# One straight program per engine for eight batches, in place of rounds and barriers

## The chip, the cores and the metric

The kernel runs on one core of one Trainium2 chip. The core has five engines with a queue each: TensorE (PE: matmuls, transposes and their weight loads), VectorE (DVE), ScalarE (ACT), GpSimd (POOL) and SyncE (SP, which here only issues DMAs). Each engine executes its own instructions in the order in which they were written; engines wait for each other on semaphores. The metric is the time of one execution on the device, in microseconds (us).

## The reference

For each of 8 batches of 750 tokens of width 192:

```python
scores = x @ w + b                                  # keep the 525 best tokens of 750, in order of score
h  = take(x, top_k(scores, 525))
n  = layernorm(h);  q, k, v = n @ Wq, n @ Wk, n @ Wv          # 12 heads of 16
qp = exp(q' proj - |q|^2/2 - max) + eps;  kp = exp(k' proj - |k|^2/2 - max_all) + eps
h  = h + ((qp @ (kp.T @ v)) / (qp @ sum(kp))) @ Wo            # first half: linear attention
u  = layernorm(h);  probs = softmax(u @ w_router.T)           # 4 experts, each keeps its best 262 tokens
y  = layernorm(u) * gamma1 + beta1, masked by the experts that chose the token
mlp, q, k, v = split(y @ w1.T + b1)
a  = softmax(q k.T / 4) v                                     # second half: full attention, 525 x 525 x 12
out = h + u + gate * ([gelu(mlp), a] @ w2.T + b2)
```

Query and key of both halves are kept to float32 precision by splitting each into three bfloat16 parts (high, middle, low) and stacking the products that matter on the contraction axis: 7 blocks of 16 rows (`BLOCKS`, `PART_A`, `PART_B`), plus 3 rows for a shift that is subtracted before the exponential.

## The kernel before, in words

**Choosing tokens.** A block of its own comes first (lines 214 to 378). For all eight batches ACT's queue loads `xs`, DVE forms scores (line 291), SP writes them out and reads them back as a row broadcast to all partitions (lines 263 and 268), DVE counts for each token how many beat it (line 305), and POOL scatters the tokens by rank with 6 indirect DMAs per batch (line 374) into `sorted_x` in HBM. A barrier of all engines ends the block.

**Rounds.** Then `one_round(c, a, b, d)` is called ten times (lines 1348 to 1354; five of the calls are one body in a hardware loop). A round works on up to three batches: the second half ("pass B") of batch b, the first half ("pass A") of batch a = b + 1, and load and first layernorm ("pass C") of batch c = b + 2; it also stores batch d = b - 1. Each round is an `nc.Block` and ends with `nc.all_engine_barrier`. Within it `weave` merges the passes of each engine into one order by due times in slots (`AT`, `EARLY`, `PRE`, `ATT`). Slots fix only the order in which an engine's instructions are written; nothing waits for a slot.

**Pass B of a round.** DVE ranks the router's probabilities: 20 operations at line 1268, then `chosen`, `gate` and the masked `ym` (lines 1273 to 1285). PE transposes `ym` to `yT` (line 641) and projects Q0, Q1, K0, K1 (line 651), V, V4 (line 661) and the hidden features g0 to g5 (line 651). ACT, DVE and POOL split Q and K into three parts (lines 1000, 1294, 1003, 1084), in `left_b` and `part_b`, which lie in the buffers `gT_w` and `pT`. SP writes each part to HBM (`away`, line 530) and reads it back seven times over as blocks of 16 partitions into `sa` and `sk` (`back`, line 539). A part is read back as soon as that part is written. This trip is called the stack below. Then 93 steps (`NS + OFF + PV_LAG + 1`): `first` (two score matmuls, line 799, whose maxima DVE takes, line 1302), 29 steps later `second` (scores again with the shift, line 824, exponential on ACT, line 1014), and every fourth step `weigh` (16 matmuls, line 838). At the end NdT (transposes, line 669), the division, AT, and z0 to z4 (lines 895 and 898), whose results DVE scales into `z` (lines 1324, 1328). `z` and `aTb` lie in the buffer `sa`, so the next batch's `sa` can't be read in before the result is stored.

**Pass A.** PE transposes `xn`, projects q, k, v (lines 641, 651, 661) and sums squares (line 700); q and k make the same trip into `pq` and `pk`; features mq, mk (line 676) for the maxima, a shift that goes through POOL and a DMA (lines 1053, 724, 568), features fk and fq with the exponential, ctx, nd, ndT, aT, wo; then DVE's second and third layernorm, router (line 1224), softmax, and SP's broadcast of the probabilities into `fk_nd` (lines 572, 575).

In slots of the round before: xT to v at 0.5 to 2.5, yT at 6, mq at 12 to 17, the first step at 18, mk at 21 to 24, g4 and g5 at 20 and 23, fk from 34, `second` from 47, prob at 99, NdT from 111, z after it.

## Time and profile before

| | |
|---|---|
| median of 3 runs | 1913.67 us (1904.64 to 1925.94) |
| the profiled execution | 1923.42 us |
| its span | 1921.7 us, mean granted TensorE clock 0.781 |
| PE, DVE busy | 1386.2 us (72%), 990.5 us (52%) |
| ACT, POOL busy | 607.6 us (32%), 413.7 us (22%) |
| DMA queue of SP | 45188 packets, 89.46 MB, 22.8% of 16 engines' span |

A share of busy time is a mean over stages with different limits. What a change is worth has to be read stage by stage, from what each stage waits for last. The chain of waits that ended last is spread over many lines (none has more than 1% of the span), so the profile is read below by windows of one round and by the order of instructions at its seams. A granted clock of 1.0 is 2.4 GHz, 0.5 is 1.2 GHz.

### The profile page before, as it was taken

To read this page: it belongs to the slowest core of one execution; us is meant where nothing else is said; L and a number is where in the kernel's file an instruction comes from. 1 tells how busy PE (TensorE), PEld (TensorE's weight loads), DVE (VectorE), ACT (ScalarE), POOL (GpSimd) and SP (SyncE) were. 2 spreads that over 40 slices of the span, in tenths; PEclk is the share of its full clock that TensorE was granted. 3 is DMA by queue.
4 is the path that set the end of the run, shared out by engine and by line. 5 is a ranking of instruction groups with operands and counts; after the bars stand their busy time and mean duration, and the time that the engine had idled before them with its cause. 6 is when DMAs were issued, how large, how long until landed. Compare 5 with 4: busy or idle time off the path is not lost. (4 is left out here: it accounts for less than half of the span.)

```text
span 1921.7 us, 25786 instructions
## 1 busy us (share of the span) xinstructions
PE 1386.2 (72%) x9552; PEld 944.8 (49%) x9552; DVE 990.5 (52%) x3125; ACT 607.6 (32%) x1513; POOL 413.7 (22%) x281
## 2 busy tenths in 40 slices
PE   0006438698878976898869877897779876985697
PEld 0005326455655564655645566455555555554445
DVE  3742055456636652655546653666355654665271
ACT  0002203155214613253315522352315431450243
POOL 3751422031204021311203110401212120410000
PEclk9997558579775987599757977598858976796689
DMA  2625017201440018001620136001900153000500
GB/s 115 162 75 93 2 35 130 41 2 29 100 86 3 10 42 164 3 1 28 136 53 2 28 71 116 3 10 38 157 15 1 28 119 68 2 20 10 84 1 10
DMA packets 51229, 100.62 MB, mean 52 GB/s; under 512 B 15098, under 2 KB 37415, under 8 KB 50256
## 3 DMA queue, kind: packets, MB, share of 16 engines
q1 hardware_dynamic: 45188, 89.46, 22.8%
q0 software_dynamic: 4608, 4.66, 0.9%
q10 hardware_dynamic: 1300, 4.70, 0.6%
q8 instruction: 86, 1.41, 0.3%
q14 instruction: 47, 0.39, 0.1%
HBM read 70.50 MB, written 27.32 MB: 51 GB/s over the span
## 5 line engine op out<-in xcount | busy, mean ns | idle before, releaser
L1302 DVE TENSOR_REDUCE mxh<-ps 105x1 f32<-105x263 f32 x960 | 357.3, 423 | 311.8 <-PE ps L799 305.4
L799 PE MATMUL ps<-sk,sa 112*105 112x263 bf16 x960 | 296.8, 393 | 110.5 <-DMA sk<-part_d 86.8
L1014 ACT ACTIVATE pT<-ps 105x263 f32<-105x263 f32 x960 | 306.5, 397 | 191.8 <-PE ps L824 189.2
L799 PEld LDWEIGHTS ps<-sk,sa 112*105 112x105 bf16 x960 | 136.4, 161 | 253.0 <-issue 126.4
L824 PE MATMUL ps<-sa,sk 115*105 115x263 bf16 x960 | 229.4, 313 | 12.5 <-ACT pT L1014 6.8
L651 PE MATMUL ps<-yT_nd,w_s 96*128 96x263 f32 (+3 forms) x640 | 200.6, 477 | 7.6 <-issue 3.7
L641 PE MATMUL ps<-ident,xn 105*96 105x105 f32 x160 | 27.0, 329 | 213.1 <-PEq L1346 179.1
L824 PEld LDWEIGHTS ps<-sa,sk 115*105 115x105 bf16 x960 | 123.0, 136 | 89.8 <-ACT pT L1014 79.3
L651 PEld LDWEIGHTS ps<-yT_nd,w_s 96*128 96x128 f32 (+3 forms) x640 | 140.0, 226 | 50.0 <-issue 18.5
L838 PE MATMUL ps<-pT,va 105*32 105x263 f32 x1920 | 139.0, 409 | 5.2 <-ACT pT L1014 5.2
L1168 DVE TENSOR_REDUCE top<-ps 105x12 f32<-105x768 f32 x80 | 76.4, 955 | 122.2 <-PE ps L676 120.5
L1268 DVE SCALAR_TENSOR_TENSOR unread<-fk_nd,prob,tie 105x525 bf16<-105x525 f32 x160 | 119.3, 809 | 21.4 <-issue 17.2
L641 PEld LDWEIGHTS ps<-ident,xn 105*96 105x96 f32 x160 | 20.8, 165 | 220.3 <-issue 210.1
L1041 POOL TENSOR_TENSOR rstd<-var_e,neg_half 105x5 f32<-105x5 f32 x24 | 28.9, 1203 | 437.1 <-DVE var_e L1135 437.0
L676 PE MATMUL ps<-proj_k,pk 112*105 112x64 bf16 (+1 forms) x960 | 98.7, 275 | 33.5 <-DMA pk<-sh_row 29.9
L676 PEld LDWEIGHTS ps<-proj_k,pk 112*105 112x105 bf16 (+1 forms) x960 | 99.6, 209 | 44.3 <-DMA pk<-sh_row 32.1
L1058 POOL TENSOR_SCALAR fk_nd<-fk_nd 105x768 f32<-105x768 f32 x40 | 85.5, 2137 | 120.1 <-ACT fk_nd L915 119.2
L895 PE MATMUL ps<-w2h_s,gT_w 128*105 128x192 f32 x480 | 96.0, 355 | 8.5 <-ACT sa L915 8.5
L915 ACT ACTIVATE gT_w<-ps 128x526 f32<-128x526 f32 x48 | 27.8, 609 | 213.9 <-PE ps L651 213.8
L895 PEld LDWEIGHTS ps<-w2h_s,gT_w 128*105 128x105 f32 x480 | 87.3, 190 | 11.3 <-ACT sa L915 9.9
L915 ACT ACTIVATE fk_nd<-ps 105x768 f32<-105x768 f32 (+1 forms) x64 | 47.0, 735 | 134.4 <-PE ps L676 107.7
L915 ACT ACTIVATE xT<-ps 96x840 f32<-96x840 f32 (+1 forms) x32 | 18.5, 602 | 206.3 <-PE ps L641 206.3
(158 smaller groups left out, 1819.5 us busy)
## 6 DMA issues: line engine op xcount, KB each, us to landing
pq<-part_d SPq DMA_DIRECT2D x56, 197.2 KB, 6.1
pk<-part_d SPq DMA_DIRECT2D x56, 197.2 KB, 7.2
sa<-part_d SPq DMA_DIRECT2D x56, 197.2 KB, 5.8
sk<-part_d SPq DMA_DIRECT2D x56, 197.2 KB, 6.1
part_d<-work SPq DMA_DIRECT2D x48, 197.2 KB, 5.8
fk_nd<-prob_row SPq DMA_DIRECT2D x8, 861.3 KB, 5.2
part_d<-gT_w SPq DMA_DIRECT2D x24, 197.2 KB, 5.2
part_d<-pT SPq DMA_DIRECT2D x24, 197.2 KB, 7.4
```

The source lines that it names most:

```text
L651: ins = pe.matmul(ps[0:m, k + i, 0:W2C], w[0:kk, g, c0:c0 + m], src[0:kk, g, W2C * i:W2C * (i + 1)], start=(g == 0), stop=(g == 1))
L676: ins = pe.matmul(ps[0:TP, k + h // 8, M * (h % 8):M * (h % 8 + 1)], src[0:depth, h, cols(t)], proj_k[0:depth, :], start=True, stop=True)
L799: pe.matmul(ps[0:TP, a_bank["s1", item], 0:n], sa[0:SK, h, cols(t)], sk[0:SK, h, W2C * half:W2C * half + n], start=True, stop=True).then_i ...
L824: pe.matmul(ps[0:TP, a_bank["s2", 2 * i + half], 0:W2C], sk[:, h, cols(t)], sa[:, h, W2C * half:W2C * (half + 1)], start=True, stop=True). ...
L838: ins = pe.matmul(ps[32 * j:32 * (j + 1), PV_BANK + half, 0:W2C], va[:, t, GH * g + j, :], pT[:, n % 2, j, W2C * half:W2C * (half + 1)], s ...
L895: pe.matmul(ps[0:TP, k, 0:C], gT[:, f, cols(t)], w2h_s[:, f, :], start=(f == 0), stop=False)
L915: takes(act.activation(dst, src, func, scale=scale), name)
L1014: act.activation(pT[:, n % 2, i % GH, W2C * half:W2C * (half + 1)], ps[0:TP, a_bank["s2", 2 * i + half], 0:W2C], ACT.Exp, scale=DH ** -0.5 ...
L1058: pool.tensor_scalar(fk[:, t, :], fk[:, t, :], 1e-4, None, ALU.add).then_inc(q["eps_k"], 1)
L1168: takes(dve.tensor_reduce(top[:, i, t, :], wide(f"{pre}{t}").rearrange("p (h m) -> p h m", m=M), AX.X, ALU.max), f"{pre}{t}")
L1268: go(dve.scalar_tensor_tensor(out=place().bitcast(BF16)[:, 0:K], in0=prow[:, e, :], scalar=prob[:, e, t:t + 1], in1=tie[:, t, :], op0=ALU. ...
L1302: dve.tensor_reduce(mxh[:, h, t, half:half + 1], ps[0:TP, a_bank["s1", item], 0:W2C - half], AX.X, ALU.max).then_inc(q["s1_free"], 1)
```

## The change

The ten rounds, the hardware loop, the block for choosing tokens and all barriers between them go. There is one `nc.Block`; each engine has one straight program in which all batches are woven by due time `PERIOD * b + AT[slot]` with `PERIOD = 140`. Semaphores count on over all batches. The core of the diff:

```diff
-PART_A = (0, 0, 0, 1, 1, 1, 2)
-PART_B = (0, 1, 2, 0, 1, 2, 0)
+PART_A = (0, 1, 2, 0, 1, 0, 1)
+PART_B = (1, 2, 0, 2, 0, 0, 1)
+ROWS_A = (0, 1, 2)
+ROWS_B = (0, 1, 2, 0)
+READS_A = ((0, 3, 0), (3, 2, 0), (5, 2, 0))
+READS_B = ((0, 3, 1), (3, 2, 2), (5, 2, 0))
+PERIOD = 140
+SELECT, SELECT_EACH = -45, 18
+AT = {"xn_load": -16, "ln1": -12, "xn": -9, "xT": 0, "xT4": 0.8, "q0": 1.6, "q1": 3.4, "k0": 5.2, "k1": 7, "v": 8.8,
+      "v4": 10.8, "ssT": 11.6, "ss": 13, "top": 30, "shift": 35, "ctx": 57, "ctxT": 59.5, "nd0": 62, "nd1": 64.5,
+      "nd2": 67, "aT": 74.5, "aT4": 75.5, "load": 40, "wo": 77, "wo4": 79.5, "ln2": 80.5, "u": 84.5, "ln3": 88,
+      "router": 91.5, "prob": 101, "y": 101.1, "exps": 103.5, "ranks": 110, "yT": 129, "yT4": 130, "Q0": 131,
+      "Q1": 132.8, "K0": 134.6, "K1": 136.4, "V": 138.4, "V4": 140.4}
+AT.update({f"mq{t}": 18 + 1.1 * t for t in range(TT)})
+AT.update({f"mk{t}": 24.5 + 1.1 * t for t in range(TT)})
+AT.update({name: 154 + 2 * f for f, name in enumerate(HIDDEN)})
+SCORES, STEP = PERIOD + 30, 0.8
+TAIL = SCORES + STEP * (NS + OFF + PV_LAG + 1) + 1
+AT.update({f"NdT{t}": TAIL + 0.9 * t for t in range(TT)})
+AT.update({f"z{t}": TAIL + 8.5 + 2.7 * t for t in range(TT)})
...
-            nc.all_engine_barrier(sems_to_clear=range(once[0].num, once[-1].num + 1))
...
+                def away(b, i, part, signal, count, slot):
+                    sp.wait_ge(q[signal], count)
+                    if b:
+                        sp.wait_ge(q[f"stack{i}"], 16 * READS * b)
+                    for r, k in enumerate(part_rows[i]):
+                        if k == part:
+                            sp.dma_start(part_d[i][:, DH * r:DH * (r + 1), :].rearrange("g d (h c) -> (d h) g c", c=KP),
+                                         split[i][:, part, :, :]).then_inc(away_sem[i], 16)
+                def back(b, i):
+                    sp.wait_ge(away_sem[i], 16 * len(part_rows[i]) * (b + 1))
+                    for r, m, lo in part_reads[i]:
+                        sp.dma_start((pq, pk, sa, sk)[i][DH * r:DH * (r + m), :, :].rearrange(
+                            "p (g h) c -> p g (h c)", g=2),
+                            part_d[i][:, DH * lo:DH * (lo + m), :].rearrange("g p c -> p g c")).then_inc(
+                            q[f"stack{i}"], 16)
...
+                    for i, pre in ((2, "Q"), (3, "K")):
+                        yield on(b, AT[f"{pre}1"] + 1.5)
+                        away(b, i, 0, "hi_b", 4 * b + 2 * (i - 1), 0)
+                        yield on(b, AT[f"{pre}1"] + 3.5)
+                        away(b, i, 1, "mid_b", 4 * b + 2 * (i - 1), 0)
+                        yield on(b, AT[f"{pre}1"] + 6.5 + i - 2)
+                        away(b, i, 2, "lo_b", 4 * b + 2 * (i - 1), 0)
+                        if b:
+                            sp.wait_ge(q["s2_ready"], SECOND * b)
+                            sp.wait_ge(q["stored"], 16 * b)
...
+                weave([weights()] + [select(b) for b in range(B)]
+                      + [p(b) for b in range(B) for p in (first_half, second_half)])
...
+                            if name == "Q0":
+                                if b:
+                                    filled(act, b - 1, f"z{TT - 1}")
+                                    act.wait_ge(q["p_used"], TT * NG * b)
...
             nc.all_engine_barrier(sems_to_clear=every)
-
-        one_round(0, None, None)
-        one_round(1, 0, None)
-        one_round(2, 1, 0)
-        with nc.Fori(2, B - 1) as b:
-            one_round(b + 1, b, b - 1, b - 2)
-        one_round(None, B - 1, B - 2, B - 3)
-        one_round(None, None, B - 1, B - 2, last=True)
```

In words, what else it holds:

- **Choosing tokens** is now batch by batch: `select(b)` is due at slot -45 + 18 b (load, scores, row, ranks, six scatters), so batch 0 is chosen first and batches 1 to 7 in between the first half of batch 0. Its buffers lie inside `sa`, `va` and `gT_w`; the first read into `sa` waits until all is scattered. The weights' loads and preparation are woven in too.
- **Order.** Relative to a batch's own slot 0 (its xT), the attention steps of the batch before it are due at 30 to 104, their NdT to z4 at 105.4 to 124.7, the batch's router ranks (now in pass A) at 110 to 124.3, `ym` after them, `yT` at 129, its Q to V4 at 131 to 140.4, the next batch's xT to ss at 140 to 153, g0 to g5 at 154 to 164, the next batch's mq at 158 and mk at 164.5, the first step at 170. So yT, Q, K, V now come ahead of the next batch's xT to v, and all g and mk ahead of the steps.
- **Stacks.** For each, three parts are written (four for K, 13 writes a batch for 12), and all reads wait for all writes of that stack; then three reads of 48, 32 and 32 partitions in place of seven of 16. Batch b's reads into `sa` also wait for batch b - 1's last `second` and its store.
- **PSUM.** `begin` gives each job the pair of banks that was claimed longest ago among those allowed to it; most of pass A may use two pairs, where it mostly had one.
- **Residual.** h + u is formed by POOL in place, written to `base_d` and loaded again late in pass B, in place of a copy at the start of a round.

## Rows read from the trace of the kernel before

**Rows 1.** Windows: core 0 with its columns; choosing tokens, first half of batch 0.

```profile
core 0: us, PE busy (x) PEld busy (x) DVE busy (x) ACT busy (x) POOL busy (x), PEclk, DMA share, GB/s
0.00:131.00 131.00, 0.00 (x0) 0.00 (x0) 67.96 (x218) 5.46 (x17) 78.93 (x69) 1.00 0.42 125
...
147.00:284.00 137.00, 66.32 (x487) 48.98 (x488) 38.38 (x134) 21.80 (x39) 33.34 (x22) 0.59 0.22 43
```

**Rows 2.** One line's instructions: the last operation before yT, once per batch.

```profile
L1285 DVE COPY ym<-chosen x8: 162/164/165, 308.8 to 1766.4; 105x5 f32<-105x5 f32 x8
```

**Rows 3.** Windows of one steady round: seam, projections, wait, first steps, later steps.

```profile
702.00:728.50 26.50, 18.46 (x78) 12.73 (x78) 19.84 (x58) 9.30 (x18) 8.77 (x5) 0.71 0.44 100
728.50:756.50 28.00, 26.97 (x159) 21.43 (x159) 7.50 (x9) 10.50 (x21) 4.72 (x4) 0.85 0.96 173
756.50:767.40 10.90, 0.01 (x1) 0.00 (x0) 0.00 (x0) 0.61 (x1) 0.00 (x0) 0.71 0.75 136
767.40:826.00 58.60, 50.33 (x277) 33.80 (x277) 34.07 (x93) 15.62 (x30) 20.36 (x12) 0.50 0.01 2
826.00:888.80 62.80, 56.71 (x577) 32.00 (x576) 40.41 (x153) 38.09 (x116) 6.61 (x4) 1.00 0.03 9
```

**Rows 4.** Timeline of PE: NdT, last z, round's start, yT, first step, next NdT.

```profile
677.52 2.40 PE L669 MATMUL ps<-ident,yT_nd 128*105 128x128 f32 x15 [0.73 <-ACT yT_nd L986]
...
698.69 0.81 PE L898 MATMUL ps<-w2a_s,sa 96*105 96x192 f32 x4
705.89 1.99 PE L641 MATMUL ps<-ident,xn 105*96 105x105 f32 x10 [6.38 <-issue]
...
728.52 1.63 PE L641 MATMUL ps<-ident,ym 105*96 105x105 f32 x8 [1.21 <-DVE ym L1285]
...
767.44 0.65 PE L799 MATMUL ps<-sk,sa 112*105 112x263 bf16 x2 [10.93 <-DMA sk<-part_d]
...
888.85 2.40 PE L669 MATMUL ps<-ident,yT_nd 128*105 128x128 f32 x15 [0.73 <-ACT yT_nd L986]
```

**Rows 5.** Timeline of PE, same round: two g, one g, one mk, first fk.

```profile
747.50 3.81 PE L651 MATMUL ps<-yT_nd,w_s 96*128 96x263 f32 x16
...
769.98 3.71 PE L651 MATMUL ps<-yT_nd,w_s 96*128 96x263 f32 x8
773.49 1.25 PE L676 MATMUL ps<-proj_k,pk 112*105 112x64 bf16 x12
...
797.20 1.29 PE L676 MATMUL ps<-proj_k,pk 115*105 115x64 bf16 x12 [3.28 <-DMA pk<-sh_row]
```

**Rows 6.** Timeline of DVE: z's add and bands, last of 20 router ranks.

```profile
688.75 0.36 DVE L1324 TENSOR_TENSOR sa<-ps,b_s 105x192 f32<-105x192 f32 x1 [5.89 <-PE ps L898]
689.15 0.81 DVE L1328 SCALAR_TENSOR_TENSOR sa<-sa,gate,base_b 105x24 f32<-105x24 f32 x4
...
724.11 0.76 DVE L1268 SCALAR_TENSOR_TENSOR unread<-fk_nd,prob,tie 105x525 bf16<-105x525 f32 x1
```

**Rows 7.** Timeline of SP: probabilities' broadcast, first writes of pass B's stack.

```profile
676.51 0.33 SPq L575 DMA_DIRECT2D fk_nd<-prob_row  x1
...
739.42 1.40 SPq L530 DMA_DIRECT2D part_d<-gT_w  x2
```

**Rows 8.** DMA issues: out<-in, count, KB each, median us to landing.

```profile
fk_nd<-prob_row SPq DMA_DIRECT2D x8, 861.3 KB, 5.2
...
part_d<-pT SPq DMA_DIRECT2D x24, 197.2 KB, 7.4
```

**Rows 9.** Timeline, start of the run: first scatter on POOL, first transpose on PE.

```profile
44.02 1.52 POOL L374 DMA_INDIRECT sorted_x<-xs,target  x1 [28.60 <-issue]
...
147.49 1.96 PE L641 MATMUL ps<-ident,xn 105*96 105x105 f32 x10 [147.49 <-PEq L1346]
```

**Rows 10.** Timeline of PE, last round (no pass A): first step and NdT.

```profile
1805.23 0.65 PE L799 MATMUL ps<-sk,sa 112*105 112x263 bf16 x2 [14.50 <-DMA sk<-part_d]
...
1895.74 1.23 PE L669 MATMUL ps<-ident,yT_nd 128*105 128x128 f32 x9 [0.73 <-ACT yT_nd L986]
```

More of the change, by code:

```diff
@@ L419, in tower @@
         chosen = sb("chosen", [TP, E, TT])
[L420 removed]
+        gates = [sb(f"gate{i}", [TP, E, TT]) for i in range(2)]
         h1, at, y, aT = tok, xn, ym[:, :, 0:C], xT
@@ new lines, in tower @@
+        tie_s = gT_w[0:SP_P, 0:SP_T * N // 2].bitcast(BF16).rearrange("p (t n) -> p t n", t=SP_T)
+        row = [gT_w[0:SP_P, SP_T * N // 2:SP_T * N // 2 + N], sa_w[0:SP_P, 2 * X:2 * X + N]]
+        above = va_w[0:SP_P, X:X + N // 2].bitcast(BF16)
+        prod = va_w[0:SP_P, X + N // 2:X + N // 2 + C]
+        tw = va_w[0:SP_P, X + N // 2 + C:X + N // 2 + 2 * C]
+        tb = sb("tb", [SP_P, 1])
+        score = sb("score", [SP_P, 2, SP_T])
+        score_b = sb("score_b", [SP_P, 2, SP_T])
+        rank = sb("rank", [SP_P, 2, SP_T])
@@ L465, in tower @@
-        a_bank, a_before = attention_banks()
-        def bank_free(pe, key):
-            if key is not None:
-                pe.wait_ge(q[key[0] + "_free"], key[1] + 1)
-        def filled(eng, name):
-            eng.wait_ge(ready[jobs[name][0]], jobs[name][1])
-        def taken(eng, name):
-            eng.wait_ge(free[jobs[name][0]], jobs[name][1])
-        def taken_all(eng, some):
+        ready = [sem(f"q_ps_ready{i}") for i in range(4)]
+        free = [sem(f"q_ps_free{i}") for i in range(4)]
@@ L481, in taken_all, with bank, filled, taken @@
+        jobs, of_pair = {}, [0] * 4
+        held, came = [None] * 8, [-1] * 8
+        a_bank = {}
+        def bank(b, name):
+            return 2 * jobs[b, name][0]
+        def filled(eng, b, name):
+            eng.wait_ge(ready[jobs[b, name][0]], jobs[b, name][1])
+        def taken(eng, b, name):
+            eng.wait_ge(free[jobs[b, name][0]], jobs[b, name][1])
+        def taken_all(eng, b, some):
             for name in some:
-                taken(eng, name)
-        def takes(ins, name):
-            ins.then_inc(free[jobs[name][0]], 1)
+                taken(eng, b, name)
@@ new lines, in second @@
+                def second(b, i):
+                    h, t = GH * (i // 20) + i % GH, i % 20 // GH
+                    if i % 20 == 0:
+                        pe.wait_ge(q["neg_in"], 16 * NPART * (NG * b + i // 20 + 1))
+                    for half in range(2):
+                        k = claim_item("s2", second_banks(i + OFF))
+                        pe.matmul(ps[0:TP, k, 0:W2C], sk[:, h, cols(t)], sa[:, h, W2C * half:W2C * (half + 1)],
+                                  start=True, stop=True).then_inc(q["s2_ready"], 1)
@@ new lines, in hidden @@
+                def hidden(b):
+                    for f, name in enumerate(HIDDEN):
+                        yield on(b, name)
+                        if f == 0:
+                            act.wait_ge(away_sem[2], 16 * len(part_rows[2]) * (b + 1))
+                            act.wait_ge(q["lo_b"], 4 * (b + 1))
+                        out_of(b, name, split2(gT[:, f, :]), halves(b, name, 128), ACT.Gelu)
+                weave([weights()] + [p(b) for b in range(B) for p in (first_half, second_half, hidden)])
```

1948 lines of the change are left out of this document (980 added, 968 removed), and 6 rows, old and new, of the table AT.

## The prediction

> **What bounds the kernel now.** I read three views: windows over stages, one line's instructions for the pace of the rounds, and the timeline at the seams of one steady round.
>
> The last operation ahead of yT runs at 308.8 us for batch 0 and at 1766.4 for batch 7, so a batch takes (1766.4 - 308.8) / 7 = 208.2 us [rows 2]. The run is 308.8 of start, 7 x 208.2 = 1457.6, and 155.3 of end up to the span of 1921.7. In the start, choosing tokens takes 131 us with PE idle, DVE busy for 68 and POOL for 79; then the first half of batch 0 runs alone, PE busy 66 of 137 us [rows 1]. PE starts at 147.5 [rows 9].
>
> No engine fills a round. Going by PE [rows 4], with times of one round:
> - P, yT to first step, 728.5 to 767.4: 38.9 us. It ends with 10.9 us in which PE does nothing and waits for `sk`, while the DMA engines are 75 to 96% busy [rows 3].
> - S, steps, 767.4 to 888.9: 121.4 us, PE busy 107 of them; its first 58.6 us run at the granted clock 0.5, that is 1.2 GHz, the rest at 1.0 [rows 3].
> - T, NdT to the last z, 677.5 to 699.5: 22.0 us.
> - R, last z to yT, 699.5 to 728.5: 29.0 us: the barrier (PE idle 6.4), 20 router ranks of 0.76 on DVE, `chosen` and `ym`. PE does pass A's xT to v meanwhile, 18.5 us busy [rows 3, 4, 6].
>
> The four add up to 211.3, the distance from one NdT to the next (677.5 to 888.9). The mean period is 208.2, so I use only differences of pieces.
>
> What matters is that P, S, T are one chain that comes back on itself: `gT_w` and `pT` hold Q's and K's parts until z has been read, `sa` holds the result until it is stored. The change keeps these buffers single, so P, S and T of successive batches still can't overlap. Only R, the start and the waits within the pieces are open to it.
>
> **The change, part by part.**
>
> R and T. The barrier goes, and the ranks run on DVE during T. They can start when the broadcast lands: issued at 676.5 [rows 7], landing 5.2 later [rows 8], that is 4.2 after NdT's start at 677.5. Then 20 ranks at a pace of about 0.69 (0.76 each, slightly overlapped; the 20 take some 13.7) [rows 6], four of the five z's between them (0.36 + 0.81 = 1.2 each, 4.7 in all) [rows 6], some 1.5 of waiting for the first z, and 3.7 from the last rank to yT (724.9, the end of the last, to 728.5) [rows 4, 6]: 27.8 us from NdT to yT, in place of 22.0 + 29.0 = 51.0. PE ends its z at 22.0, so it idles about 6 there. Saved: 23. Bounds: 22 (ranks wholly hidden) and 34 (the broadcast 6 later).
>
> P. PE's part of it grows: xT to v move from R to behind V. PE was busy 18.5 + 27.0 = 45.4 us between the last z and the first step [rows 3]; g4, g5 come in at 1.9 each (two took 3.81 at the high clock) [rows 5] and five mk at about 0.75 each at that clock (half of 1.25 and a little) [rows 5]: 53 us. The DMAs: 28 block reads and now 13 writes of 197.2 KB [rows 8], 8085 KB in all, since the next batch's pq and pk must land before mk, and mk stands ahead of the first step. Before, SP wrote pass B's first part 10.9 us after yT (739.4) [rows 4, 7]. At the rate of the DMA windows, 173 falling to 136 GB/s, say 160 [rows 3], 8085 KB take 50.5 us; at the rate of the broadcast, 861.3 KB in 5.2 us less about 2 of latency (an estimate: 270 KB/us) [rows 8], 30 us. Reads of 48 and 32 partitions lie between blocks of 16 and that broadcast to 105; against them stands that reads now wait for all three writes, four times. I take 42: 10.9 + 42 + 5 for the mk behind it = 58 us, 19 more than 38.9. Bounds: 53 (PE) and 66 (10.9 + 50.5 + 5).
>
> The Trainium skill (SBUF — State Buffer, section "Door 1: The DMA port swizzle") says that a transfer's rate depends on how many of 16 ports its partitions reach: 16 partitions in a row reach four, 32 or 48 reach eight. That speaks for the wider reads; by it alone reads would take about half, P would fall to PE's 53 and the sum below by 7 x 5 = 35 us, to some 1670, within the forecast's own range. That the present reads hold 16 partitions and move 136 to 173 GB/s while the DMA engines are nearly all busy [rows 3] doesn't contradict it; no row shows a wider one of this form.
>
> S. Out of it go g4 and g5, at the low clock 3.7 each, and five mk at 1.25 [rows 5]: 13.6 us of PE, in a stage where PE is busy 86% [rows 3]. The wait for fk's shift, 3.3 us [rows 5], gets shorter (eight slots in place of six between shift and fk, and 0.8 per step). I take 16 off: 105.5 us. Bounds: 90.5, the steps of the last round without pass A (1805.2 to 1895.7) [rows 10], and 121.4. The low clock at its start I leave as it is: P still has waits for DMAs ahead of the first step, and it is after such a wait that it fell [rows 3].
>
> Sum of a period: 58 + 105.5 + 27.8 = 191.3, against 38.9 + 121.4 + 51.0 = 211.3 before: 20.0 less. So 208.2 - 20.0 = 188.2, rounded up to 190 for head-of-line waits between passes that I can't place; x 7 = 1330 us.
>
> Start. PE's first transpose was at 147.5, and batch 0's first scatter at 44.0 [rows 9], late because eight loads stood ahead of its row. Now six scatters of 1.5 us, a load and a layernorm follow at once: the first transpose at about 48, some 100 earlier. The first half of batch 0 took 308.8 - 147.5 = 161 us [rows 2, 9]. Into it come seven selections, 68 / 8 = 8.5 us of DVE and about 9 of POOL each [rows 1, 9], and the weights' DMAs. Both engines are mostly idle there (DVE 38, POOL 33 of 137) [rows 1], but it is a chain of short dependent steps, and queues are in order: behind a select's wait for its row on DVE stand q's and k's parts and all maxima, behind six scatters stand the low parts. I take 3 us for each of six, 18. yT(0) comes at 48 + 161 + 18 = 227, say 228, 81 earlier. Bounds: 209 and 260.
>
> End. Batch 7 runs alone as before, 155.3 us; its stacks with wider reads save about 4: 151.
>
> The residual's trip to HBM and the store cost nothing: they are due while SP and the DMA engines are idle (0 to 3% busy during S) [rows 3]; without that cover, 394 KB three times, some 4 us each.
>
> Total: 228 + 1330 + 151 = 1709, and 1.7 around the span: 1711 us, against 1923.4 of the profiled execution. That one was 0.5% above the median of 1913.7, so I name 1705.
>
> **The rivals.**
> - The clock stays at 2.4 GHz through S. For it: PE's wait of 10.9 ahead of the first step may be gone, and with the high clock S runs at the pace of its second part. Then S is about 98 (29 steps at 0.85 or so, near what DVE needs for two maxima, then 64 as now less 3), P 53, T + R 28: 179. Total 228 + 7 x 179 + 151 + 2 = 1634. Against it: the first half of batch 0, with PE half busy, has a mean clock of 0.59 [rows 1], and at the start of S PE is no denser. The Trainium skill (TensorE: Matmul & The Clock Gate, Part 1) says that activity releases the throttle and idling brings it back; the trace agrees (0.5 after the wait, 1.0 once `second` runs too).
> - The period stays: what R gives, P takes back in full, through the stacks' serial writes and reads and in-order waits. Only the start is gained: 228 + 1457.6 + 151 + 2 = 1839.
> - As that, and seven selections stall batch 0 so much that the start is gained by only 10: about 1910. This is the change not doing what it says.
> - Slower. SP stands at each `back` until all writes of that stack have landed (7.4 us under load) [rows 8], and the next stack's writes are issued only then, behind the reads. If write, landing and seven blocks (1380 KB at 160 KB/us = 8.6) don't overlap at all, a stack is 7.4 + 8.6 + 1 = 17, P = 10.9 + 68 + 5 = 84; with S unchanged the period is 84 + 121.4 + 27.8 - 3.1 = 230, the total 228 + 1610 + 155 + 2 = 1995. It decides from a P of about 73 on, 15.5 us per stack.
>
> **How the numbers follow.** Chances: forecast 0.57, its own range 1640 to 1790 (P, S, T + R off by some 10 per period together, the start by 20); clock 0.14; period stays 0.17; start lost too 0.05; slower 0.07. The range of 1610 to 1850 takes in the first three but for their tails. About 1% is what a measurement can tell here. Faster by over 1%: 0.57 + 0.14 + 0.17 = 0.88; same 0.05; slower 0.07.
>
> **What would show it.** From `ym` of batch to batch: 190 us, not 208 (no gain) or 179 (clock). From yT to the first step: 58, with PE's wait there on `pk`'s blocks and mk. Windows over the first 30 us of S: clock 0.5. From NdT to yT: 28, PE idle 6 on DVE's `ym`. yT(0) at 228. A landing of the block reads per KB well below the present one would confirm the wider reads. I am wrong if the steps take 120 us again, if P is over 70, or if batch 0 is held up by selections by more than 40 us.

## The result and the profile after

Measured beside each other, the kernel before took 1918.1 us and the changed one 1843.2 us (medians of 4 runs each): a ratio of 0.961 (95% interval 0.957 to 0.966). That is 3.9% faster, where 11% was forecast. The profiled execution of the changed kernel has a span of 1838.0 us, against 1921.7.

The pace of the batches, from the line of [rows 2] in the changed kernel (name, operation, count, duration in ns, first and last start in us):

```profile
L1327 DVE COPY ym<-chosen x8: 160/164/165, 253.6 to 1692.8; 105x5 f32<-105x5 f32 x8
```

The run is 253.6 of start (308.8 before), seven periods of (1692.8 - 253.6) / 7 = 205.6 (208.2 before), and 145.2 of end (155.3). Gained: 55.2 + 7 x 2.6 + 10.1 = 83.5 us of span; 65.3 of it lies in the start and the end, which occur once, and only 18.2 in the seven periods.

PE's timeline of one steady round, the answer to [rows 4, 5] (start, duration, line, operation, count, idle time before it and what ended that):

```profile
868.27 1.99 PE L359 MATMUL ps<-ident,ym 105*96 105x105 f32 x10 [8.36 <-DVE ym L1327]
871.32 9.32 PE L369 MATMUL ps<-yT_nd,w_s 96*96 96x263 f32 x32 [1.06 <-ACT yT_nd L923]
...
903.67 2.02 PE L369 MATMUL ps<-yT_nd,w_s 96*128 96x263 f32 x8 [0.37 <-ACT gT_w L801]
918.17 2.37 PE L395 MATMUL ps<-proj_k,pq 112*105 112x64 bf16 x24 [12.49 <-DMA pq<-part_d]
920.60 3.85 PE L369 MATMUL ps<-yT_nd,w_s 96*128 96x263 f32 x8
...
931.33 3.85 PE L369 MATMUL ps<-yT_nd,w_s 96*128 96x263 f32 x8
934.98 6.05 PE L395 MATMUL ps<-proj_k,pk 112*105 112x64 bf16 x60
940.85 1.10 PE L537 MATMUL ps<-sk,sa_w 112*105 112x263 bf16 x4
```

```profile
1046.14 1.20 PE L388 MATMUL ps<-ident,yT_nd 128*105 128x128 f32 x9 [0.82 <-ACT yT_nd L912]
...
1074.38 1.99 PE L359 MATMUL ps<-ident,ym 105*96 105x105 f32 x10 [8.37 <-DVE ym L1327]
```

From yT to the first step 940.85 - 868.27 = 72.6 us (38.9 before), the steps 1046.14 - 940.85 = 105.3 (121.4 before), from NdT to yT 1074.38 - 1046.14 = 28.2 (51.0 before). What the two later pieces give, 38.9 us, the first takes back but for some 5 (2.6 in the mean period). In it PE stands 12.5 us for `pq`, with g3 to g5 queued between the five mq behind that wait; then g runs at 3.85 each, where it took 2.02 before the wait. The granted clock is 1.00 up to 905.7, where that wait begins; it is 0.86 over the window from 905.7 to 911 and 0.50 from there on.

What PE waits for is on SP's timeline (writes of parts are L660, reads into the stacks L667; the duration is that of issuing):

```profile
877.76 2.97 SPq L660 DMA_DIRECT2D part_d<-gT_w  x3
882.81 1.25 SPq L667 DMA_DIRECT2D sa_w<-part_d  x3
884.15 2.02 SPq L660 DMA_DIRECT2D part_d<-pT  x4
896.62 1.25 SPq L667 DMA_DIRECT2D sk<-part_d  x3
897.97 1.70 SPq L660 DMA_DIRECT2D part_d<-work  x3
908.34 1.25 SPq L667 DMA_DIRECT2D pq<-part_d  x3
909.69 1.64 SPq L660 DMA_DIRECT2D part_d<-work  x3
920.35 1.25 SPq L667 DMA_DIRECT2D pk<-part_d  x3
```

Each stack's writes are issued right behind the reads of the stack before, and its own reads only when these writes have landed: reads at 882.8, 896.6, 908.3 and 920.4, 13.8, 11.7 and 12.0 us apart. The DMA issues (count, KB each, median us to landing) show how late a write lands in that place:

```profile
part_d<-work SPq DMA_DIRECT2D x48, 197.2 KB, 9.1
...
pk<-part_d SPq DMA_DIRECT2D x16, 394.5 KB, 8.8
part_d<-gT_w SPq DMA_DIRECT2D x24, 197.2 KB, 2.2
```

The first stack's writes, with nothing in front of them, land in 2.2 us; those behind reads take 9.1 (`work`) and 9.9 (`pT`). By the trace's single transfers, the packets of the four `pT` writes issued from 884.15 on start at 891.3, when the reads in front of them, from 883.7 to 892.2, are all but over, and end at 896.0. Windows, the answer to [rows 3] (engines busy, granted clock, DMA share, GB/s):

```profile
877.70:930.00 52.30, 37.75 (x205) 30.20 (x204) 8.74 (x11) 17.06 (x34) 9.06 (x8) 0.80 0.77 159
931.00:940.80 9.80, 9.68 (x74) 8.53 (x74) 4.79 (x5) 0.73 (x2) 0.00 (x0) 0.50 0.00 0
940.80:970.00 29.20, 26.33 (x149) 16.25 (x148) 23.47 (x71) 8.27 (x11) 11.12 (x7) 0.50 0.06 17
```

Four stacks take 52.3 us at 159 GB/s; when the last has landed, PE still has the last mq, g5 and all mk to do at 1.2 GHz.

### The profile page after: what moved, and what is told of

Its sections match the earlier page's. It is cut to its first block, busy times and chain, and to the rows that moved or that the text cites. A ratio compares the mean times of both kernels' runs of the same rounds, so it can differ in the third digit from the quotient of the medians.

```text
span 1838.0 us, 26059 instructions
## 1 busy us (share of the span) xinstructions
PE 1360.4 (74%) x9552; PEld 938.0 (51%) x9552; DVE 968.1 (53%) x3125; ACT 604.1 (33%) x1513; POOL 404.7 (22%) x282
## 4 chain that ended last, share of the span: by engine, by line
PE 45%; DVE 21%; DMA 18%; issue 5%; ACT 5%; SPq 3%; POOL 3%; DVEq 0%; ACTq 0%; POOLq 0%
PE ps L537 8%; PE ps L369 8%; PE ps L557 7%; PE ps L395 6%; PE ps L573 6%; DVE unread L1309 6%; DVE mxh L1365 5%; DMA part_d<-work 4%; DMA pq<-part_d 3%; DMA part_d<-pT 3%; DMA fk_nd<-prob_row 3%; PE ps L379 2%; SPq L739 2%; ACT pT L955 1%; PE ps L359 1%
## 5 line engine op out<-in xcount | busy, mean ns | idle before, releaser
L955 ACT ACTIVATE pT<-ps 105x263 f32<-105x263 f32 x960 | 306.0, 397 | 217.4 <-PE ps L557 214.2
L537 PE MATMUL ps<-sk,sa_w 112*105 112x263 bf16 x960 | 290.6, 385 | 30.4 <-DVE mxh L1365 17.9
L557 PE MATMUL ps<-sa_w,sk 115*105 115x263 bf16 x960 | 220.4, 305 | 13.8 <-ACT pT L955 6.8
L369 PE MATMUL ps<-yT_nd,w_s 96*128 96x263 f32 (+3 forms) x640 | 212.1, 499 | 12.1 <-ACT yT_nd L923 8.5
L537 PEld LDWEIGHTS ps<-sk,sa_w 112*105 112x105 bf16 x960 | 134.4, 156 | 164.3 <-DVE mxh L1365 130.8
L557 PEld LDWEIGHTS ps<-sa_w,sk 115*105 115x105 bf16 x960 | 116.5, 131 | 93.6 <-ACT pT L955 84.1
L573 PE MATMUL ps<-pT,va_w 105*32 105x263 f32 x1920 | 135.9, 401 | 5.1 <-ACT pT L955 5.1
L395 PE MATMUL ps<-proj_k,pq 112*105 112x64 bf16 x480 | 47.2, 274 | 88.6 <-DMA pq<-part_d 88.5
L359 PE MATMUL ps<-ident,ym 105*96 105x105 f32 x80 | 15.9, 385 | 109.1 <-DVE ym L1327 109.1
L395 PEld LDWEIGHTS ps<-proj_k,pq 112*105 112x105 bf16 x480 | 46.9, 208 | 96.5 <-DMA pq<-part_d 91.6
L634 PEld LDWEIGHTS ps<-w2h_s,gT_w 128*105 128x105 f32 x480 | 82.9, 181 | 12.4 <-ACT sa_w L801 9.9
L1055 POOL TENSOR_SCALAR work<-work 128x526 f32<-128x526 f32 x48 | 75.2, 1567 | 3.8
## 6 DMA issues: line engine op xcount, KB each, us to landing
part_d<-work SPq DMA_DIRECT2D x48, 197.2 KB, 9.1
part_d<-pT SPq DMA_DIRECT2D x32, 197.2 KB, 9.9
```

Of the source, the lines that this page charges most:

```text
L369: ins = pe.matmul(ps[0:m, k + i, 0:W2C], w[0:kk, g, c0:c0 + m], src[0:kk, g, W2C * i:W2C * (i + 1)], start=(g == 0), stop=(g == 1))
L395: ins = pe.matmul(ps[0:TP, k + h // 8, M * (h % 8):M * (h % 8 + 1)], src[0:depth, h, cols(t)], proj_k[0:depth, :], start=True, stop=True)
L537: pe.matmul(ps[0:TP, k, 0:n], sa[0:SK, h, cols(t)], sk[0:SK, h, W2C * half:W2C * half + n], start=True, stop=True).then_inc(q["s1_ready"], 1)
L557: pe.matmul(ps[0:TP, k, 0:W2C], sk[:, h, cols(t)], sa[:, h, W2C * half:W2C * (half + 1)], start=True, stop=True).then_inc(q["s2_ready"], 1)
L573: ins = pe.matmul(ps[32 * j:32 * (j + 1), 2 * PV_PAIR + half, 0:W2C], va[:, t, GH * g + j, :], pT[:, n % 2, j, W2C * half:W2C * (half + 1) ...
L634: pe.matmul(ps[0:TP, k, 0:C], gT[:, f, cols(t)], w2h_s[:, f, :], start=(f == 0), stop=False)
```

## The experiments

Each is a change to the changed kernel, or to the kernel before where it says so, timed beside the kernel before on the same chip. Ratios are to that kernel.

**1 (e1). g out from behind `pq`'s wait.**

```diff
-AT.update({name: 154 + 2 * f for f, name in enumerate(HIDDEN)})
+AT.update({name: 154 + 0.6 * f for f, name in enumerate(HIDDEN)})
```

> The six hidden features g0 to g5 are due at 154 to 157, ahead of the first mq at 158, instead of 154 to 164; nothing else changes. In the changed kernel g3 to g5 (3.85 us each at the low clock) stand between the mq, behind a wait of 12.5 us for pq. Theory (the four stacks in a row set the first step): the wait for pq is filled by the three g, mk then waits for pk's blocks, which land about 62 us after yT; yT to first step goes from 72.6 to about 62 + 5 = 67, the period from 205.6 to about 200, the time from 0.961 of the kernel before to about 0.94. Rival (PE's own work is what fills this stretch): 3 x 3.85 us of PE work would be done in idle time, so the stretch would fall by all 11.5 us, to 61, and the time to about 0.92.

Measured 0.940 (0.935 to 0.944), period (1661.3 - 254.4) / 7 = 201.0. From yT to the first step it is 67.6 us. PE now waits once more, for `pk`:

```profile
908.35 6.09 PE L395 MATMUL ps<-proj_k,pq 112*105 112x64 bf16 x60 [6.46 <-DMA pq<-part_d]
920.83 6.10 PE L395 MATMUL ps<-proj_k,pk 112*105 112x64 bf16 x60 [6.39 <-DMA pk<-part_d]
```

The g behind the wait were worth about 5 of the 14.6 us by which this piece missed the forecast. The rest is the stacks'.

**2 and 3 (e2, e3). The reads' width.** One read of 112 partitions (which needs 28 writes instead of 13), and seven of 16, as before the change, but after all writes of the stack.

Experiment 2, then experiment 3 (part B likewise):

```diff
-ROWS_A = (0, 1, 2)
-READS_A = ((0, 3, 0), (3, 2, 0), (5, 2, 0))
+ROWS_A = PART_A
+READS_A = ((0, 7, 0),)
```

```diff
-READS_A = ((0, 3, 0), (3, 2, 0), (5, 2, 0))
+READS_A = ((0, 1, 0), (1, 1, 1), (2, 1, 2), (3, 1, 0), (4, 1, 1), (5, 1, 0), (6, 1, 1))
```

> Each stack is written as seven blocks in place of three or four and read back by one transfer to 112 partitions in place of three to 48, 32 and 32. Bytes written rise from 13 to 28 blocks of 197.2 KB per batch, bytes read stay. Theory (the reads' rate is set by how widely one transfer is spread over partitions): the 6312-byte packets of the reads, 540 ns on average in the changed kernel, fall to 350 or less; a stack's reads take 5 us instead of 8.3, its writes 2.5 us more; the period changes by less than 4 us either way. Rival (the packets cost 540 ns whatever the spread): reads stay at 8.3 us, writes add 2.5 us to each of four stacks, yT to first step goes from 72.6 to 82 and the time to about 1.00 of the kernel before.

> The stacks are written as in the changed kernel, but read by seven transfers of 16 partitions each as in the kernel before, all of them after all writes of that stack. Theory (the wider reads gained a little): packets of 6312 bytes go from 540 back to 580 to 620 ns, each stack takes 0.6 to 1.2 us longer, the period 2.5 to 5 us, the time goes from 0.961 to about 0.97 to 0.98. If a transfer of 16 partitions is limited as such, since nothing else now runs between, packets go to 700 and more and a stack takes 11 to 13 us to read: the time would be 1.00 or more.

Experiment 2: 0.961 (0.957 to 0.966), period 206.4. Experiment 3: 0.994 (0.992 to 0.997), period (1767.1 - 261.7) / 7 = 215.1. Windows over comparable stretches with transfers under way, experiment 3, then the changed kernel, then experiment 2:

```profile
922.20:960.00 37.80, 21.14 (x115) 16.23 (x113) 2.81 (x4) 13.85 (x28) 5.91 (x5) 0.83 0.87 139
```

```profile
882.80:920.40 37.60, 23.17 (x138) 18.27 (x136) 3.71 (x5) 13.66 (x28) 5.90 (x5) 0.86 0.80 167
```

```profile
890.30:928.40 38.10, 24.14 (x128) 18.81 (x129) 4.72 (x6) 11.78 (x24) 4.73 (x4) 0.82 0.83 224
```

139, 167 and 224 GB/s. In the traces a 6312-byte packet of these reads takes 726, 540 and 370 ns on average with 16, 48 (and 32), and 112 partitions. The Trainium skill (SBUF — State Buffer, section "Door 1: The DMA port swizzle") has the order right: 4, 8 and 16 ports. By the number of ports alone the times would halve at each step (an estimate from that page); here the steps save 26 and 31%. Against the kernel before the wider reads save far less: there the same packets, read 16 partitions at a time as each part was written, took 578 ns on average. Experiment 3's theory expected 580 to 620; what came, 726 ns and some 10.5 us for a stack's reads, is nearer to what its second case names. Experiment 2 gains nothing, since it writes twice the bytes: a stack's reads get some 2 us shorter, and the writes behind them end as much later. Experiment 3 says what the wider reads are worth once all reads wait for all writes: without them the new order's period would be 215.1, longer than before the change.

**4 (e5). The stack part of the change alone, in the kernel before.**

```diff
+READS_A = ((0, 3, 0), (3, 2, 0), (5, 2, 0))
 def back(i, part):
-    sp.wait_ge(away_sem[i][part], 16)
+    if part < 2:
+        return
+    for k in range(NPART):
+        sp.wait_ge(away_sem[i][k], 16 * sum(p == k for p in part_rows[i]))
```

> The kernel before, rounds and barriers kept, with the stack part of the change alone: part orders, layout in HBM, 13 writes, reads by 48, 32 and 32 partitions that wait for all writes of their stack, written stack by stack on SP's queue. Theory (wide reads alone gain a little, but waiting for all writes gives it back; the round is still set by four stacks in a row): the four stacks took 49.7 us from first write to last landing, they will take 4 x 12 = 48; the period stays within 3 us of 208.2 and the time within 1.5% of the kernel before. Rival (the wide reads are what made the changed kernel faster, since with reads of 16 partitions it was only 0.6% faster than before): the period falls by 6 us or more and the time to 0.97.

Measured 1.010 (1.005 to 1.014), period (1780.5 - 307.4) / 7 = 210.4. Reads that run faster but wait for all three writes are no gain: the kernel before read a part's blocks while the next part was still being made. That the wait costs what the width gives is the difference of two numbers (experiment 3's 9.5 us per period for the width, and this run's loss of 2.2 for both together); no run reads wide without the wait.

**5 (e6). All selections ahead of batch 0.**

```diff
-SELECT, SELECT_EACH = -45, 18
+SELECT, SELECT_EACH = -171, 18
```

> In the changed kernel all eight selections are due before batch 0's first half (first due slot -171 instead of -45, same distance of 18), so they no longer lie in it. Theory (weaving them in gained 55 us at the start, by overlap with a first half whose engines are mostly idle): the first transpose comes at about 130 us as in the kernel before, batch 0's first half takes 161 us or less again, yT of batch 0 comes at 290 to 300 instead of 254, and the time goes from 0.961 to about 0.98. Rival (the selections in between cost the first half as much as they save): yT of batch 0 comes at 260 or before, the time stays at 0.96.

Measured 0.991 (0.987 to 0.994), where 0.98 was expected. First transpose and `ym`:

```profile
168.00 1.96 PE L359 MATMUL ps<-ident,xn 105*96 105x105 f32 x10 [168.00 <-DVE xn L1185]
```

```profile
L1327 DVE COPY ym<-chosen x8: 161/165/168, 314.6 to 1757.9; 105x5 f32<-105x5 f32 x8
```

Alone, the first half of batch 0 takes 314.6 - 168.0 = 146.6 us. With seven selections woven in it takes 253.6 - 52.1 = 201.5. So they cost 54.9, 7.8 each, and weaving them in still brings 61 us against this order. Some 20 of these 61 are not overlap: in a row, the new selections are slower than the old block (first transpose at 168.0, expected at 130, and at 147.5 in the kernel before). Why was not tested. The period here is 206.2: the selections don't touch it.

**6 (e4). The next batch's first half ahead of yT.** xn is loaded and normalized earlier, xT to k stand ahead of yT, Q to V behind, so that two stacks are under way before Q needs yT (batch 0 keeps its old times for xn).

```diff
-AT = {"xn_load": -16, "ln1": -12, "xn": -9,
+AT = {"xn_load": -40, "ln1": -36, "xn": -33,
...
-      "ranks": 110, "yT": 129, "yT4": 130, "Q0": 131,
+      "ranks": 110, "yT": 147.5, "yT4": 148.3, "Q0": 149.1,
...
-AT.update({name: 154 + 2 * f for f, name in enumerate(HIDDEN)})
+AT.update({name: 157 + 0.15 * f for f, name in enumerate(HIDDEN)})
```

> Only due times change: the next batch's xT to k1 come right after the last z (its load and first layernorm are moved ahead of the router ranks for that), then yT, Q, K, V, then its v, ss, all g, mq and mk, so that pass A's two stacks go to the DMA queue first, while DVE still ranks, and pass B's after them. That is the order of the kernel before, without its barrier. Theory (the stretch is a chain of four stacks of 12 us each that starts with the first write): the first write comes some 9 us after the last z instead of 8.4 + 9.5 + 0 = 18 after it, and PE's 8.4 us of idling for ym is filled; from last z to first step 81 us now, about 9 + 4 x 12 + 3 = 60 then; the period falls from 205.6 to about 186, the time to about 0.89. Rival (PE's work and the low clock set it, not when the stacks start): PE fills 8.4 us more, the period falls by 8 at most, the time to about 0.93. Second rival: DVE has the first layernorm of the next batch ahead of the ranks, ym comes later by 5 us and with it Q and K, and nothing is gained.

Measured 0.921 (0.917 to 0.925), period (1621.0 - 255.6) / 7 = 195.1. From the last z to the first step 65.4 us, 81 in the changed kernel, 60 expected. The ratio is nearer to the rival's 0.93 than to the theory's 0.89, but the period falls by 10.5, more than the 8 that the rival allows. SP's timeline:

```profile
845.75 2.97 SPq L660 DMA_DIRECT2D part_d<-work  x3
850.64 1.25 SPq L667 DMA_DIRECT2D pq<-part_d  x3
851.99 9.10 SPq L660 DMA_DIRECT2D part_d<-work  x2
862.56 2.79 SPq L660 DMA_DIRECT2D part_d<-gT_w  x2
865.44 0.40 SPq L660 DMA_DIRECT2D part_d<-work  x1
868.16 1.25 SPq L667 DMA_DIRECT2D pk<-part_d  x3
```

`pk`'s reads come 17.5 us after `pq`'s, not 12: k's parts are late.

**7 and 8 (e7, e8). Two variants of it**: g behind mq instead of ahead, and reads of 112 partitions.

> As the run with pass A's projections right after the last z, and in addition g0 to g5 are due behind mq instead of ahead of it, so that ACT's wait for Q's writes does not hold up PE's banks before mq. Theory (the first step still waits for the four stacks, which there took 54 us from first write to last landing): nothing moves, 0.92 of the kernel before. Rival (PE's idle of 2.8 + 3.9 us and the paced mq before the first step set it): period 4 to 6 us shorter, 0.90.

> As the run with pass A's projections right after the last z, and in addition stacks written as seven blocks and read by one transfer to 112 partitions. A stack's reads take 5 us instead of 8, its writes about 2.5 us more, as a run showed on the changed kernel, where it made no difference. Theory (the chain of four stacks sets the first step): no difference here either, 0.92 within 0.01. If writes can be hidden behind PE's work here, since the chain starts earlier, the reads' gain stays: period 5 us shorter, 0.90.

Measured 0.922 (0.919 to 0.926) and 0.921 (0.918 to 0.924), periods 194.8 and 193.5: no move clear of the intervals. In the first, mk is done at 893.3 and PE stands 6.8 us until the first step at 900.1. PE's order doesn't set that moment, and the width of the reads, paid for with writes, doesn't move it; the last stack does.

**9 (e9). k's parts out from behind yT on ACT.** On ACT the middle part of k stood behind a copy of Q.

```diff
-      "ranks": 110, "yT": 147.5, "yT4": 148.3, "Q0": 149.1,
-      "Q1": 150.5, "K0": 151.9, "K1": 153.3, "V": 154.7, "V4": 156.1}
+      "ranks": 110, "yT": 147.5, "yT4": 148.3, "Q0": 150.4,
+      "Q1": 151.6, "K0": 152.8, "K1": 154, "V": 155.2, "V4": 156.4}
```

> Edit: as the run in which the next batch's first half stands ahead of yT, but Q and K of the second half are due 1.3 to 0.7 us later, so that on ACT the middle part of k's second half (L867) comes before the copies of Q, which wait for yT. In that run ACT stood from 851.4 to 859.6 on Q0 while this 0.6 us copy was queued behind it, and k's last stack writes were issued at 862.6. Theory (the start of the steps is set by the chain of four stacks on SP's queue, one behind the other): the writes of k leave some 8 us earlier, the three stacks behind it too, the first step comes 7 us earlier per period (195 to 188), ratio to before 0.895. Rival (the start of the steps is set by PE's own work or by the projections of the second half): 0.92 as before the edit.

Measured 0.927 (0.921 to 0.934), period 195.3. A miss, and SP's timeline says why:

```profile
855.55 1.57 SPq L660 DMA_DIRECT2D part_d<-work  x2
869.72 0.30 SPq L660 DMA_DIRECT2D part_d<-gT_w  x1
870.12 0.40 SPq L660 DMA_DIRECT2D part_d<-work  x1
872.98 1.25 SPq L667 DMA_DIRECT2D pk<-part_d  x3
```

k's third part now stands on SP behind Q's first (`gT_w`), which waits for yT. The wait only changed queues.

**10 (e10). The same, with the reads issued by POOL.**

```diff
-    sp.wait_ge(away_sem[i], 16 * len(part_rows[i]) * (b + 1))
+    pool.wait_ge(away_sem[i], 16 * len(part_rows[i]) * (b + 1))
     for r, m, lo in part_reads[i]:
-        sp.dma_start((pq, pk, sa, sk)[i][DH * r:DH * (r + m), :, :].rearrange(
+        pool.dma_start((pq, pk, sa, sk)[i][DH * r:DH * (r + m), :, :].rearrange(
```

> Edit: e9, with the twelve block reads of a batch issued by POOL instead of SP, so that the writes of a stack on SP's queue never stand behind the reads of the stack before. Theory (a write queued behind reads on the same queue lands 9 to 10 us after its issue where a lone one takes 2.2; the stacks are serial for that reason): writes land during the reads before them, a stack costs its read time of some 8.3 us in place of 12, yT to first step loses another 8 to 12 us as far as PE's own work (about 47 us between last z and first step) allows; period 180 to 183, ratio 0.87 to 0.88. Rival A (the DMA engines are the shared resource, whichever queue the transfers are in): as e9, 0.895. Rival B (POOL, which also makes the low parts, is held up by the issues and waits): 0.92 or worse.

Measured 0.915 (0.909 to 0.922), period (1605.5 - 252.5) / 7 = 193.3: 2 us, not 12 to 15. The rivals aren't told apart by it: experiment 9 itself came to 0.927, not to the 0.895 assumed for A, and B said 0.92 or worse.

**11 (e11). Steps ahead of mk**, in experiment 1.

```diff
-      "v4": 10.8, "ssT": 11.6, "ss": 13, "top": 30, "shift": 35,
+      "v4": 10.8, "ssT": 11.6, "ss": 13, "top": 40, "shift": 42,
...
-AT.update({f"mk{t}": 24.5 + 1.1 * t for t in range(TT)})
-AT.update({f"fk{t}": 43 + 1.1 * t for t in range(TT)})
+AT.update({f"mk{t}": 34 + 1.1 * t for t in range(TT)})
+AT.update({f"fk{t}": 48 + 0.8 * t for t in range(TT)})
```

> Edit: the run with g ahead of mq (0.9395), and mk with all that hangs on it (top, shift, fk, fq) due some 10 us later, so that the first ten or so steps stand ahead of mk in PE's queue and don't wait for pk's stack, the last of the four to land. Theory (the first step waits for pk's stack only because mk stands in front of it; sk had landed 20 us before): the first step comes about 12 us earlier, five mk at 1.25 us then lie among the steps at the low clock, so 5 to 7 us per period are gained, ratio 0.915 to 0.92. Rival (the row maxima on DVE, 0.96 each for mk, and the later shift cost in the steps what the start gains): 0.94, no move.

Measured 0.943 (0.937 to 0.950), period (1670.6 - 259.9) / 7 = 201.5. The steps do start 56.0 us after yT instead of 67.6:

```profile
917.97 1.10 PE L537 MATMUL ps<-sk,sa_w 112*105 112x263 bf16 x4
919.54 2.83 PE L537 MATMUL ps<-sk,sa_w 112*105 112x263 bf16 x8 [0.47 <-DVE mxh L1365]
924.35 1.29 PE L395 MATMUL ps<-proj_k,pk 112*105 112x64 bf16 x12 [1.98 <-DMA pk<-part_d]
```

But they last 1038.75 - 917.97 = 120.8 instead of 105.7. In the windows the clock of 0.50 lasts until about 965, 47 us after the first step, against 35 in experiment 1 (from 926.7 to about 962). The rival held: what the start gains the steps give back.

**12 and 13 (e12, e13). The order mended on SP**, in experiment 9 (all on SP) and experiment 10 (reads on POOL).

```diff
-yield on(b, AT[f"{pre}1"] + 6.5 + i)
+yield on(b, AT[f"{pre}1"] + 6.5 - 0.6 * i)
 away(b, i, 2, "lo", 4 * b + 2 * (i + 1), 0)
```

> Edit: e9, with the low part of k's stack due on SP's queue ahead of the first part of Q's stack instead of behind it. In e9 the writes of k's first two parts left at 855.6, but the low part at 870.1, since Q's first part, which waits for yT, stood in front of it in SP's in-order queue; pk's reads came at 873.0, as late as without e9's edit. Theory (the chain of four stacks sets the first step; e9 moved the wait from ACT's queue to SP's): the low part leaves at about 857, pk's reads at about 864 instead of 873, the two stacks behind it up to 9 us earlier. In the run with reads on POOL mk ended 59 us after the transposes of xT, against 67 to the first step in e9, so at most 8 us per period are to be had before PE's own work sets the first step: period 187 to 190, ratio 0.895 to 0.91. Rival (the DMA engines' rate sets the chain from Q's stack on, idle time ahead of pk's reads costs nothing): 0.927 as e9.

> Edit: e10 (block reads on POOL), with the same change of order for k's low part as e12. In e10 the DMA queues had nothing to do between the landing of pq, about 851, and k's low part at 855.7, and the writes of the last stack, issued at 859 to 862, landed at 879 beside the reads of two other stacks. Theory (the DMA engines' rate is shared: four stacks need some 40 us wherever their transfers are queued, so what helps is to start them without a gap): the last stack lands 4 to 7 us earlier, first step at the 59 us that mk needs or just behind, period 187 to 190, ratio 0.89 to 0.90. Rival (the last writes' landing is bound to the reads in front of them, whatever the gap before): 0.915 as e10.

Measured 0.911 (0.905 to 0.917) and 0.909 (0.902 to 0.915), periods 192.7 and 192.8. Experiment 12 gained 2.6 us per period on experiment 9, not 5 to 8; experiment 13 gained 0.5 on experiment 10. Both come to the same. SP in experiment 12:

```profile
844.87 1.25 SPq L667 DMA_DIRECT2D pq<-part_d  x3
847.05 2.97 SPq L660 DMA_DIRECT2D part_d<-work  x3
857.10 1.25 SPq L667 DMA_DIRECT2D pk<-part_d  x3
859.73 3.34 SPq L660 DMA_DIRECT2D part_d<-gT_w  x3
869.45 1.25 SPq L667 DMA_DIRECT2D sa_w<-part_d  x3
870.80 2.14 SPq L660 DMA_DIRECT2D part_d<-pT  x4
882.78 1.25 SPq L667 DMA_DIRECT2D sk<-part_d  x3
```

`pk`'s reads now come 12.2 us behind `pq`'s, not 17.5 as in experiment 6, and the next two 12.4 and 13.3 us behind those. A window over all four, in experiment 12, and one in experiment 13:

```profile
844.90:892.00 47.10, 38.39 (x261) 31.90 (x261) 13.05 (x15) 15.41 (x32) 7.08 (x6) 0.86 0.80 164
```

```profile
840.90:886.50 45.60, 38.25 (x261) 31.74 (x261) 12.83 (x15) 13.05 (x26) 12.47 (x18) 0.85 0.81 169
```

Two ways to issue the same bytes, 164 and 169 GB/s at a DMA share of 0.8. In experiment 13 the last stack's writes left at 857.5 to 860.6, ahead of `sa`'s reads, and SP had nothing in front of them but writes; yet they had landed only at 877:

```profile
877.07 1.60 POOL L1010 DMA_DIRECT2D sk<-part_d  x3 [15.17 <-DMA part_d<-pT]
```

So here it isn't the place in a queue. Another issuing engine still meets the same 16 DMA engines, busy with reads. The Trainium skill (DMA: Bandwidth & Descriptors, section "Issuing engines are not separate DMA queues") says that transfers run on the same 16 engines whichever engine issued them; the trace agrees. On a queue of their own, these writes had two stacks' reads beside them (857.9 to 874.6) and took 12.0 us to landing (median), and `pk`'s last two, issued at 842.1 and 844.0 beside the reads of one stack, had their last packets at 851.4 and 852.9, some 9 us later; behind the reads of one stack, in experiment 12, the last stack's took 10.2. Experiment 13 is not a clean test of the DMA rate, though: with `pk`'s writes done at 852.9, POOL issued `pk`'s reads only at 856.3, behind two operations of its own on `gT_w` (L1069) that waited for ACT until 852.9 and 855.2. What a third engine's queue would give was not tried.

**14 (e14). One stack less**, in experiment 12. It leaves out the trip of q for batches 1 to 7, so its result is not the reference's, and its time only prices that trip.

```diff
 def away(b, i, part, signal, count, slot):
+    if b and i == 0:
+        return
```

> Edit: e12 without pq's three writes and three reads for batches 1 to 7: pq keeps q of batch 0, so the maxima and fq of the other batches are of that q; this part is left out, all instructions of the engines stay. Theory (the DMA engines' rate paces the four stacks: in e12 they moved 164 GB/s at a share of 0.80 from 844.9 to 892.0, and PE stood 4.8 us for the last): with three stacks the last lands some 10 us earlier, PE goes from mk to the first step without a wait, 59 us after the transposes of xT in place of 63.5: 4 to 5 us per period less, 188, ratio 0.89 to 0.895. Rival A (the clock stays high where PE doesn't stand ahead of the steps): with the granted clock at 1.0 in the first 30 us of the steps too, they take some 10 us less, period 178 to 180, ratio 0.85 to 0.86. Rival B (transfers don't pace the start of the steps, DVE's maxima or PE do): 0.911 as e12.

Measured 0.892 (0.886 to 0.898), period (1574.8 - 258.4) / 7 = 188.1: the number expected of the rate. From xT's transposes to the first step 58.0 us (63.5 in experiment 12), PE waits 1.05 instead of 4.8. Rival B falls. Rival A falls too:

```profile
863.50:868.20 4.70, 3.73 (x61) 3.31 (x60) 3.94 (x5) 0.61 (x1) 0.00 (x0) 1.00 0.50 111
868.20:875.30 7.10, 5.93 (x60) 5.61 (x61) 5.60 (x6) 0.00 (x0) 0.00 (x0) 0.50 0.70 129
875.30:880.00 4.70, 4.47 (x14) 2.31 (x14) 4.21 (x14) 0.00 (x0) 0.43 (x1) 0.50 0.01 3
...
890.00:905.00 15.00, 15.00 (x108) 9.95 (x106) 10.05 (x30) 8.27 (x11) 11.76 (x6) 0.50 0.03 13
```

The clock is 1.00 through the five mq, which follow DVE's maxima with some 0.2 us between them, and 0.50 from 868.2 on, where mk begins, seven us ahead of the first step and before the wait of 1.05; it is 0.50 through the first 30 us of the steps as ever. So the wait ahead of the steps isn't what brings the clock down here. No run isolates what does. The steps take 104.5.

## Why the prediction was off

The measured 1843.2 us lies outside the forecast's own range of 1640 to 1790. The plan was right: R overlaps T, work moves ahead of the steps, the period is a sum of three pieces. Two of these were right to within half a us. In the period one term decided, the transfers in P; the start was missed too. Two of the forecast's own signs of being wrong came: P over 70, and batch 0 held up by the selections by more than 40 us.

- **T and R**: 27.8 forecast, 28.2 measured; PE idles 8.4 on `ym`, 6 forecast.
- **S**: 105.5 forecast, 105.3 measured. Its low clock was forecast too. The number is in part luck: the 16 us were to come off the stretch at 1.2 GHz, but that one got 25 us shorter (58.6 before, 33.6 now, from 940.8 to about 974.4) and the stretch at 2.4 GHz 9 longer (62.8 and 71.7).
- **P failed**: 58 forecast, 72.6 measured, outside its bounds of 53 to 66. By its own three terms: yT to the first writes 10.9 forecast, 877.76 - 868.27 = 9.5 measured; the transfers 42 forecast, 52.2 measured; what lies behind them 5 forecast, 10.9 measured.
  - The transfers: the step that failed is the choice of 42 between 30 and 50.5. It gave the wider reads a gain and let "reads now wait for all three writes, four times" stand as a mere counterweight. Priced, that wait cancels the gain. The bytes moved at 159 GB/s, the 160 of the upper bound. (The bound's own sum is a little low: a KB of these rows is 1024 bytes, 32 packets of 6312 bytes being 197.2 KB, so 8085 KB are 8.28 MB and take 51.7 us at 160 GB/s, not 50.5.) The 270 KB/us of the lower bound, taken from a broadcast, wasn't reached over any such stretch: single reads to 112 partitions, with twice the writes, made 224 GB/s. A stack costs 12 to 14 us: its reads some 8, then the landing of the next one's writes behind them. Experiments 3, 4 and 14 show the width, width and wait together, and one stack less; the wait alone no run shows.
  - Behind them: the forecast counted five mk at the high clock. g3 to g5 were still in the queue behind `pq`'s wait, and all of it ran at 1.2 GHz. Experiment 1 got 5 us back by moving g alone.
- **The start**: 228 forecast, 253.6 measured; 209 to 260 were its bounds. The first transpose came at 52.1, 48 forecast. A selection costs 7.8 us of batch 0's time, 3 forecast (experiment 5). The batch itself was faster than the 161 taken for it, 146.6, which hid part of this.
- **The end**: 151 forecast, 145.2 measured. In this order nearly all of the gain is the reads' width (154.3 in experiment 3); in the kernel before the same wide reads leave the end at 155.2 (experiment 4).

Together: +25.6 at the start, 7 x 15.6 = +109 in the periods (190 forecast, 205.6 measured), -5.8 at the end: 129 us on top of the forecast's sum of 1709 make 1838, the span measured.

Of the rivals, "the period stays" gave 1839 and came to within 5 us of the result. But it isn't what happened in its parts: the start gained less than it says and the period a little. The mechanism at work was that of the slower rival, stacks in series, at some 13 us each instead of 17; P came out at 72.6, just short of the 73 from which that rival decides (with its own 5 for mk, 73 is 14.3 per stack, not the 15.5 that it gives). It left S unchanged where S in fact gained 16, so with the forecast's own S even 17 per stack, a P of 84, would have made a period of 84 + 105.5 + 27.8 = 217.3, less the 3.1 between the sum and the mean: 214.2. Experiment 3 is near that case, with a P of 81.7 and a period of 215.1. The clock rival fell with experiment 14: 1.05 us of wait ahead of the steps, and 0.50 still.

What beats both kernels is in experiments 6, 12 and 13: the next batch's first half ahead of yT, and no part of k behind one that needs yT, in any queue: 0.911 and 0.909. What stays open: how much of the gap between 192.8 and 188 a smaller volume of transfers could give, since no run moved fewer bytes with the computation whole; what makes the clock fall ahead of the steps where PE doesn't stand; and what makes it rise again only after `second` has joined them (13.6 us after in the kernel before, 2.6 in the changed one).

## What to carry to other kernels

When a change makes a transfer faster but lets it start only after others have landed, price the chain, not the transfer: for each link its reads and the landing behind them that nothing overlaps (here some 8 and 4 to 6 us), or all bytes at the rate that such a chain shows, landings included. If one part of a wait goes away and the time doesn't move, look for the same part in the next in-order queue (here it went from ACT's to SP's), and when two different ways of issuing come to the same time, look for the shared resource. Work moved into a stretch that runs at the low clock is paid twice; work queued behind a wait is moved into such a stretch.
